# Attention of a language-model tower: value projection by token through DRAM, quartered key mixing, and a deferred output product

## The diff under test

The values are projected for two pairs at once, with the activations as the stationary operand, so that they leave TensorE by token instead of by channel. They are written to a DRAM tensor and read back in the tilings that the products need: for local pairs three shifted copies, for pairs with sorting the own and the mixed values. This replaces the transposes of values on TensorE and their copies on ScalarE. The tokens of the normalised activations are reordered (16 apart) when they are stored. Sums over buckets are taken of the activations, once for each sequence, and four small matmuls project them. The mixing matrix of the keys is no longer block-diagonal over 128 rows: each 64x64 quarter of the array works on its own. The values are mixed by four matmuls of 512 columns. The mixing of the next pair stands ahead of this pair's product with the values, and the output product of a pair follows the scores of the next. ScalarE alone reads the mixed keys and values. Weights come in three separate transfers, and the loops over pairs are written out.

```diff
-    w_stage = sb("w_stage", [P, 4, D])
-    w_hi = sb("w_hi", [P, 3, DC, P], F32R)
-    w_lo = sb("w_lo", [P, 3, DC, P], F32R)
...
+    w_stage = sb("w_stage", [P, 2, D])
+    wo_stage = sb("wo_stage", [P, D])
+    wv_stage = sb("wv_stage", [P, DC * D])
+    w_hi = sb("w_hi", [P, 2, DC, P], F32R)
+    w_lo = sb("w_lo", [P, 2, DC, P], F32R)
...
+    wv_hi = sb("wv_hi", [P, DC, D], F32R)
+    wv_lo = sb("wv_lo", [P, DC, D], F32R)
...
-    v_t = sb("v_t", [P, SEQ + 2 * BK])
-    v_by_t = sb("v_by_t", [P, SEQ])
     k_bk = sb("k_bk", [P, BK // 2, P])
-    v_bk = sb("v_bk", [P, BK // 2, P])
-    v_tok = [sb(f"v_tok{i}", [P, ST, P]) for i in range(2)]
...
+    v_two = sb("v_two", [P, 2, ST, P])
...
+        def shifted_values(i):
+            for dest, at, which in ((v_by_tile[0], 0, 0), (k_bk, BK, 0), (v_by_tile[1], 2 * BK, 1)):
+                by_tile = own_rows[i % 2, at:at + SEQ].rearrange("(t p) c -> p t c", p=P)
+                for half in (slice(0, ST // 2), slice(ST // 2, ST)):
+                    sp.dma_start(dest[:, half], by_tile[:, half]).then_inc(v_moved[which], 16)
+        def write_own():
+            for ab in range(2):
+                sp.dma_start(own_rows[ab, BK:BK + SEQ].rearrange("(p m) c -> p m c", m=ST), v_two[:, ab]).then_inc(v_written, 16)
+        def write_mixed(n):
+            sp.wait_ge(mix_read, n * 8 + 8)
+            sp.dma_start(mixed_rows.rearrange("(p m) c -> p m c", m=ST), v_mixed[:]).then_inc(mixed_written, 16)
...
+        def read_values(i):
+            by_tile = own_rows[i % 2, BK:BK + SEQ].rearrange("(t p) c -> p t c", p=P)
+            for half in (slice(0, ST // 2), slice(ST // 2, ST)):
+                sp.dma_start(v_by_tile[0][:, half], by_tile[:, half]).then_inc(v_moved[0], 16)
+        def read_mixed(i):
+            sp.wait_ge(mixed_written, (sort_number(i) + 1) * 16)
+            by_tile = mixed_rows.rearrange("(t p) c -> p t c", p=P)
+            for half in (slice(0, ST // 2), slice(ST // 2, ST)):
+                sp.dma_start(v_by_tile[1][:, half], by_tile[:, half]).then_inc(v_moved[1], 16)
...
+            if with_values(i):
+                sp.wait_ge(v_read, (nxt // 2) * 8 + 8)
+                if nxt + 2 < N:
+                    sp.wait_ge(wv_ready, nxt // 2 + 1)
+                    sp.dma_start(wv_stage[:], io["wv"][(nxt // 2 + 1) % (PAIRS // 2)]).then_inc(wv_loaded, 16)
+                for w in range(2):
+                    sp.wait_ge(v_moved[w], moved_by(i, w))
+                write_own()
+            if mixes(nxt):
+                sp.wait_ge(v_moved[1], moved_by(i, 1))
+                write_mixed(sort_number(nxt))
+            sp.wait_ge(pv_done, units_before(nxt))
+            sp.wait_ge(v_written, written_by(nxt // 2))
+            if mixes(nxt):
+                read_values(nxt)
+                read_mixed(nxt)
+            else:
...
-        def turn(n, local, first, last):
-            for c in range(first, last):
-                if c >= 4:
-                    pe.wait_ge(turned_read[local], n * PER[local] + max(c - 3, 4))
...
+        def project_values(d):
+            pe.wait_ge(wv_ready, d + 1)
+            for j in range(8):
+                if j >= 4:
+                    pe.wait_ge(v_read, d * 8 + (j - 3))
+                elif 2 * d % PAIRS == 0:
+                    pe.wait_ge(xn_ready, (2 * d // PAIRS + 1) * SG)
+                    pe.wait_ge(y_ready, (2 * d // PAIRS + 1) * SG)
+                elif is_local(2 * d - 1):
+                    pe.wait_ge(proj_read, 2 * d * 8 + (j + 5))
+                else:
+                    pe.wait_ge(turned_read, sort_number(2 * d) * 4 + (j + 1))
+                for k in range(2):
+                    m = 2 * j + k
+                    for kc in range(DC):
+                        ys = [y[:, kc, m * P:(m + 1) * P] for y in (y_hi, y_lo)]
+                        mm = passes(ring[:, j % 4, k * D:(k + 1) * D], ys, (wv_hi[:, kc, :], wv_lo[:, kc, :]), kc == 0, kc == DC - 1)
+                mm.then_inc(v_done, 1)
...
+        def bucket_sums(i):
+            n = sort_number(i)
+            pe.wait_ge(y_summed, (i // PAIRS + 1) * SG)
+            pe.wait_ge(w_ready, i + 1)
+            if is_local(i - 1):
+                pe.wait_ge(att_ready, i * 4)
+            else:
+                pe.wait_ge(s_read, units_before(i))
+            for kind in range(2):
+                for kc in range(DC):
+                    mm = pe.matmul(quad[:, 3, kind * NB:(kind + 1) * NB], w_stage[:, kind, kc * P:(kc + 1) * P], y_sum[:, kc, :],
+                                   start=(kc == 0), stop=(kc == DC - 1))
+            mm.then_inc(sums_done, 1)
...
-                for unit in range(4):
-                    src = (k_bk, v_bk)[unit // 2]
-                    count = held(pe, n * 4 + (unit - 1) if unit >= 2 else i * 4 + 1)
...
-                    for m in range(8):
-                        for r in range(2):
-                            at = (m % 4) * P
-                            mm = pe.matmul(quad[r * DH:(r + 1) * DH, (unit % 2) * 2 + m // 4, at:at + P],
-                                           src[:, (unit % 2) * 8 + m, r * DH:(r + 1) * DH], r_diag[:, r, :], start=True, stop=True)
-                    mm.then_inc(mix_done, 1)
-                for read in mix_read:
...
+        def mix(i):
+            n = sort_number(i)
+            pe.wait_ge(r_two_done, n + 1)
+            for k in range(2):
+                tr = pe.transpose(quad[:, 3, (2 + k) * P:(3 + k) * P], r_two[:, k, :], ident[:])
+            tr.then_inc(r_turned, 1)
+            pe.wait_ge(turned_read, n * 4 + 4)
+            for half in range(2):
+                pe.wait_ge(r_ready, n * 2 + half + 1)
+                for m in range(8):
+                    for h in range(2):
+                        for r in range(2):
+                            rows = slice(h * NB, (h + 1) * NB)
+                            mm = pe.matmul(quad[r * DH:(r + 1) * DH, half * 2 + h, m * NB:(m + 1) * NB],
+                                           k_bk[rows, half * 8 + m, r * DH:(r + 1) * DH], r_t[rows, r * NB:(r + 1) * NB], start=True, stop=True)
+                mm.then_inc(mix_done, 2)
+            pe.wait_ge(v_read, (i // 2) * 8 + 8)
+            for r in range(2):
+                for half in range(2):
+                    pe.wait_ge(mix_read, n * 8 + (r * 2 + half + 1))
+                    mm = pe.matmul(quad[:, r * 2 + half, :].rearrange("p (m c) -> p m c", c=DH), r_wide[:, r].rearrange("p u h -> p (u h)"),
+                                   v_two[:, i % 2, half * 8:half * 8 + 8, r * DH:(r + 1) * DH], start=True, stop=True)
+                    mm.then_inc(mix_done, 1)
...
+                if mixes(i + 1) and not local:
+                    pe.wait_ge(mix_read, sort_number(i + 1) * 8 + 6 + 2 * u)
...
+        project(0, 1)
+        for i in range(N):
+            nxt, local = i + 1, is_local(i)
+            scores(i, 0)
+            scores(i, 1)
+            if i:
+                out(i - 1)
+            if local:
+                scores(i, 2)
+                scores(i, 3)
+                project(nxt, 0)
+                attend(i, (0,))
+                project(nxt, 1)
+                attend(i, (1,))
+                if with_values(i):
+                    project_values(nxt // 2)
+                attend(i, (2, 3))
+                if mixes(nxt):
+                    bucket_sums(nxt)
+                    turn(nxt)
+                    logits(nxt)
+                    mix(nxt)
+                continue
+            if mixes(nxt):
+                bucket_sums(nxt)
+                project(nxt, 0)
+                logits(nxt)
+                project(nxt, 1)
+                turn(nxt)
+                if with_values(i):
+                    project_values(nxt // 2)
+                mix(nxt)
+            elif nxt < N:
+                normalise(nxt // PAIRS)
+                project_values(nxt // 2)
+                project(nxt, 0)
+                project(nxt, 1)
+            attend(i, (0, 1))
+        out(N - 1)
...
+        for i in range(N):
+            nxt, local = i + 1, is_local(i)
+            less_maximum(i, 0)
+            if i:
+                add_out(i - 1, 0, 8)
+            less_maximum(i, 1)
+            if nxt < N and nxt % PAIRS == 0:
+                normalise(nxt // PAIRS)
+            probabilities(i, 0)
+            if mixes(nxt) and not local:
+                sorting(sort_number(nxt))
+            probabilities(i, 1)
+            if local:
+                for u in (2, 3):
+                    less_maximum(i, u)
+                for u in (2, 3):
+                    probabilities(i, u)
+            if nxt < N and nxt % PAIRS == 0:
+                add_bias(nxt // PAIRS)
+            low_attended(i)
+            if mixes(nxt) and local:
+                sorting(sort_number(nxt))
+        add_out(N - 1, 0, 8)
```

More of the change, by code:

```diff
@@ L716, in attention @@
     y_ready = sem("y_ready")
+    y_summed = sem("y_summed")
     bias_added = sem("bias_added")
```

(184 more changed lines are left out.)

547 lines of the change are left out of this document (259 added, 288 removed).

## What the kernel has to compute

```
h = tok_tower(x)                       # six layers of linear mixing and feed-forward
h = h + attn(layernorm(h)) 
h = h + experts(layernorm(h))

# attn: b = 2 sequences, t = 2048 tokens, d = 256, 16 heads of 64,
# the first 4 heads local, the other 12 with sorting, 64 buckets of 32 tokens
q = heads(x @ w_q);  k, v = split(x @ w_kv);  k, v = heads(k), heads(v)
# local heads: each bucket attends to itself and its two neighbours (96 keys)
dots = einsum('bnie,bnje->bnij', blq, look_around(blk)); mask the ends
local_out = softmax(dots) @ look_around(blv)
# heads with sorting
feats = concat([bq.sum(2), bk.sum(2)], -1)          # sums over each bucket
R = softmax(relu(einsum('bud,bdv->buv', feats, W)))  # 64 x 64
bk_r = einsum('buv,bvtd->butd', R, bk)               # keys mixed over buckets
bv_r = einsum('buv,bvtd->butd', R, bv)               # values mixed over buckets
dots2 = einsum('buie,buje->buij', bq, concat([bk_r, bk], 2)) * dh ** -0.5
sink_out = softmax(dots2) @ concat([bv_r, bv], 2)    # 64 keys for each query
out = merge(local_out, sink_out) @ w_out + b_out
```

## Where the time went without the edit

| | value |
|---|---|
| time, median of 3 runs (lowest to highest) | 3061.31 us (3059.88 to 3065.31) |
| the profiled execution's own time | 3062.67 us |
| its span in the trace | 3060.9 us |
| granted TensorE clock, mean over the span | 0.96 |
| busy over the span: matmuls, VectorE, ScalarE, GpSimd | 2831.1, 1995.7, 1548.1, 659.5 us |
| data moved by DMA over the span | 86.87 MB |

### Profiler output for the unedited kernel

One profiled execution on the slowest core, in us unless ns is written; L12 is line 12 of the kernel. 1 busy time (PEld: TensorE's weight loads), 2 busy tenths in 40 slices (PEclk: granted clock), 3 DMA queues, 4 the chain that ended last, 5 costly groups with the idle time before them and its releaser, 6 DMA issues. The chain is left out here.

```text
span 3060.9 us, 56814 instructions
## 1 busy us (share of the span) xinstructions
PE 2831.1 (92%) x21302; PEld 2463.7 (80%) x21302; DVE 1995.7 (65%) x3190; ACT 1548.1 (51%) x2565; POOL 659.5 (22%) x526
## 2 busy tenths in 40 slices
PE   5999999999999999968999977899996999999997
PEld 4788888888888888856788766787885888899997
DVE  3577777777777777775767664876676434455452
ACT  1556655555665555645455544455543423355542
POOL 4111111111111111130201100111012144135443
PEclk8999999999999999978999998999997799999998
DMA  7100000000000000000000000000001212133331
GB/s 166 56 11 10 11 10 11 10 10 8 10 10 10 10 10 10 7 14 1 17 9 8 15 8 9 9 9 15 8 8 49 66 37 40 41 98 94 92 91 25
DMA packets 55482, 86.87 MB, mean 28 GB/s; under 512 B 8839, under 2 KB 35310, under 8 KB 55368
## 3 DMA queue, kind: packets, MB, share of 16 engines
q1 hardware_dynamic: 32816, 62.31, 6.4%
q0 software_dynamic: 16560, 16.89, 3.8%
q10 hardware_dynamic: 5992, 6.12, 0.6%
HBM read 62.30 MB, written 28.27 MB: 30 GB/s over the span
## 5 line engine op out<-in xcount | busy, mean ns | idle before, releaser
L309 ACT ACTIVATE t_h<-t_ps_h,t_b 128x512 f32<-128x512 f32 x384 | 266.0, 693 | 475.0 <-issue 392.0
L584 DVE TENSOR_TENSOR t_h_lo<-t_h,t_h_hi 128x512 fp32r<-128x512 f32 x384 | 264.7, 689 | 138.5 <-ACT t_h_hi L310 137.4
L423 PE MATMUL t_ps_h<-t_a_hi,t_w_hi 128*128 128x512 f32 x768 | 313.9, 409 | 12.3 <-ACT t_h_hi L310 10.5
L424 PE MATMUL t_ps_h<-t_a_hi,t_w_lo 128*128 128x512 f32 x768 | 301.4, 392 | 0.0
L436 PE MATMUL t_ps_y<-t_h_hi,t_w_hi 128*128 128x512 f32 x768 | 300.8, 392 | 0.0
L437 PE MATMUL t_ps_y<-t_h_hi,t_w_lo 128*128 128x512 f32 x768 | 299.6, 390 | 0.0
L310 ACT ACTIVATE t_h_hi<-t_ps_h,t_b 128x512 fp32r<-128x512 f32 x384 | 264.3, 688 | 0.0
L1694 PE MATMUL e_ps<-e_f_hi,e_w_hi 128*128 (+2 forms) x704 | 251.6, 357 | 0.0
L1695 PE MATMUL e_ps<-e_f_lo,e_w_hi 128*128 (+2 forms) x704 | 249.0, 354 | 0.0
L1696 PE MATMUL e_ps<-e_f_hi,e_w_lo 128*128 (+2 forms) x704 | 249.0, 354 | 0.0
L428 PE MATMUL t_ps_h<-t_a_lo,t_w_hi 128*128 128x512 f32 x768 | 237.4, 390 | 0.0
(11 more groups left out here) (273 smaller groups left out, 6918.3 us busy)
## 6 DMA issues: line engine op xcount, KB each, us to landing
e_w_stage<-in_we SPq DMA_DIRECT2D x64, 384.0 KB, 3.1
t_w_stage<-in_wf SPq DMA_DIRECT2D x56, 256.0 KB, 2.6
a_w_stage<-in_wa SPq DMA_DIRECT2D x17, 512.0 KB, 3.5
rows_for<-t_fill ACTq DMA_DIRECT2D x5, 910.0 KB
e_xr<-rows_for SPq DMA_DIRECT2D x7, 650.0 KB
out<-e_ht SPq DMA_DIRECT2D x8, 512.0 KB, 3.2
out<-e_yo POOLq DMA_DIRECT2D x8, 512.0 KB
t_a<-in_wqo SPq DMA_DIRECT2D x6, 512.0 KB, 5.6
```

The lines of the kernel that those rows point to most:

```text
L309: act.activation(h32[:, m % 2, :], ps_h[:, m % 2, :], ACT.Relu, bias=b1[:, l, m:m + 1])
L423: pe.matmul(ps_h[:, m % 2, :], w1(w_hi, par, kc, m), a_hi[:, b, kc, :], start=(kc == 0), stop=False)
L424: pe.matmul(ps_h[:, m % 2, :], w1(w_lo, par, kc, m), a_hi[:, b, kc, :], start=False, stop=False)
L584: dve.tensor_tensor(h_lo[:, m, :], h32[:, m % 2, :], h_hi[:, m, :].bitcast(F32), ALU.subtract).then_inc(h_lo_ready, 1)
```

## A guess before measuring

The prediction took TensorE to bound the attention: 102 us from 12 pairs with sorting (8.5 us each) plus 21 us from four local pairs, less 12 us idle, gave 111 us saved, so 2950 us, range 2900 to 3005 us.

## On the chip

The edit saved 2.4% of the run time.

The changed kernel takes 2989.38 us (median of 4 runs, 2987.76 to 2992.61) against 3063.27 us: the ratio is 0.9761, with a 95% interval of 0.9744 to 0.9778. That is 73.9 us less, and it lies inside the predicted range of 2900 to 3005 us; the predicted gain was 111 us. The profiled execution took 2989.66 us, and its span in the trace is 2987.9 us.

What follows compares the result with a forecast made beforehand.

Steps and rivals of the forecast that it cites:

- TensorE bounds, and fewer transposes give 5.8 us a pair: Attention: TensorE's matmuls are busy 861 of 995 us; each pair with sorting loses 48 of 64 transposes, 5.8 us.
- Mixing falls from 7.4 to 3.6 us: Pairs with sorting: keys in quarters and four wide value matmuls take about 1.8 us each, so 3.8 us go.
- The value projection costs 0.6 us more a pair: Value projection on TensorE: same columns but twice as many weight loads, about 0.6 us more for each pair.
- Sums and extra transposes cost 0.5 us: Pairs with sorting: the bucket sums and extra transposes add 0.5 us on TensorE.
- Period of 56.2 us before: Old attention: 56.2 us from one sorting pair's mixing to the next, from five starts between 1529.0 and 1753.9 us.
- Idle time grows by 1 us in each pair with sorting, and the transfers do not bind: Attention: the new order adds 12 us idle in all; DMA share is 0.03, with about 30 us a pair to hide transfers.
- The other matmuls take what they took: Attention: scores, products with the values and output products got no term in the predicted sum, a change of 0.
- The four local pairs give 21 us: Local pairs: each loses all 48 transposes and pays 0.6 us, saving 5.2 us each, 21 us.
- The way to the other side: the round trip or the chain from logits to mixing exposed for 12 us in each pair: Values' DRAM round trip or logits-to-mixing chain costs 12 us beyond savings in 12 pairs, about 3095 us; slower had chance 0.06.

## Review

### Why the prediction was right in direction and too high by half

The main cause of the measured gain is that TensorE bounds the attention and lost work there: 48 of 64 transposes in each pair with sorting. With TensorE's 48 transposes put back alone, the new kernel rose from 2989.4 to 3048.8 us, 59 us of the 74 us gained. The gain exists only together with the new order: with the product with the values put ahead of the next pair's mixing again, the kernel took 3067.9 us, as much as the old one. The two figures do not add; without the order the shorter work is filled by waits. (This run's order is not that of the old kernel either, where the previous output product and the transposes stood between the product and the mixing.)

The whole stage can be divided by work, if each TensorE instruction is given the time from its start to the next start, less the wait before the next. The forecast's terms, for 16 pairs of which 12 are with sorting, then stand beside what was measured (us, rounded):

| part of the attention | forecast | before | after | change |
|---|---|---|---|---|
| transposes | -93 | 136.2 | 49.6 | -86.6 |
| mixing of keys and values | -46 | 86.5 | 73.1 | -13.4 |
| projections of q, k and v | +10 | 290.7 | 279.3 | -11.4 |
| bucket sums and the small matmuls of the sorting | +6 | 9.4 | 19.9 | +10.5 |
| waits and pauses | +12 | 131.7 | 140.3 | +8.6 |
| scores, products with the values, output products | 0 | 338.6 | 355.8 | +17.2 |
| sum | -111 | 993.1 | 918.1 | -75.0 |

The steps of the prediction, each in turn:

- **TensorE bounds, and fewer transposes give 5.8 us a pair.** Right, and slightly high: 48 transposes took 5.24 us when added, and the stage lost 86.6 us of transposes where 93 us were forecast.
- **Mixing falls from 7.4 to 3.6 us.** This step failed, and it is the term that was mis-sized most. The price of "0.115 us for each 128 columns" is 3.69 us over the 32 calls that mixed the values of a pair before. But those calls work at half width, 128*64 in the trace, and the four calls of 512 columns that were priced with it work at full width, 128*128. Both stand in the trace as two rows a call, and a row's 128 columns take 0.055 us at width 64 and 0.113 us at width 128, from start to start. The four wide calls so take 3.6 us (1674.20 to 1677.83 in the trace after) and not 1.8 us: they save nothing against the old mixing of the values. The keys in quarters take 2.0 us, near the 1.8 us forecast. In the pair from which these times are, the mixing fell from 7.2 to 5.7 us, so the term is 1.5 us and not 3.8 us. Over all 12 pairs it gave 13.4 us where 46 us were forecast: 32 us less, while the whole forecast was 37 us too high.
- **The value projection costs 0.6 us more a pair.** It cost less: for two pairs it takes 11.6 us (1712.83 to 1724.43), so 5.8 us a pair, where 24 matmuls of 512 columns take 5.65 us (1656.63 to 1662.28). All projections together became 11.4 us shorter, where the forecast had 10 us more.
- **Sums and extra transposes cost 0.5 us.** The sums alone are 0.8 us (1655.82 to 1656.63), eight rows in the trace for four calls.
- **Period of 56.2 us before.** A misreading: 1753.9 us was the start of the last matmul of the fifth mixing, not of its first. The mixings started 55.4 us apart. The savings were not worked out from it, so the sum did not suffer.
- **Idle time grows by 1 us in each pair with sorting, and the transfers do not bind.** The size came near, 8.6 us where 12 us were forecast, but by luck. Ordinary waits fell by 14 us (131.5 to 117.4 us in the stage), and 22.9 us of pauses came that the prediction had not looked for. The one product that waited for a transfer lost 7.9 us, which seemed to bear out that the transfers do not bind. But the read-back of the values runs at 290 GB/s during the scores, and TensorE then pauses. With the values hardly moved, the kernel took 2952.6 us, 36.8 us less. With the same bytes moved after the scores, it took 2964.0 us, 25.3 us less, and the pauses fell to 3.2 us. The prediction looked for a product that waits for its values and not for what else the transfers hold up.
- **The other matmuls take what they took.** The sum left them out without a reason. Scores, products with the values and output products took 17.2 us longer for the same work. A part of it is the clock behind a pause: after the longest pause, 4.63 us, the granted clock was 0.50 over the next 2.3 us and 0.80 over the 5.6 us after them.
- **The four local pairs give 21 us.** Their 192 transposes went, yet the stage outside the ten periods (from the start of one pair's mixing to that of the next, five in each sequence) got 2.6 us longer, and the periods 77.6 us shorter. This does not place the miss, since work moved: two products with the values (7.2 us each) and the values of two pairs (5.8 us each) stood in the periods before and stand outside them after, 26 us in all. Without that the periods gained about 52 us of 75 us forecast, and the rest 23 us of the 36 us forecast (21 us for the local pairs, 15 us for the two other pairs with sorting). Part of what is missing in the rest is that the values of two pairs are projected ahead of the first scores, where TensorE comes from a low clock: 13.7 us, the first 7.4 us of them at a granted clock of 0.67. From the first transpose to the first scores it is 12.6 us longer (64.2 us against 51.5 us). Another part is the wait of 7.9 us for the first transfer. At the end the last pair's product waits 11 us for its softmax, as before, but now the previous pair's product and output product also stand behind the last mixing: 7.5 us more.
- **The way to the other side: the round trip or the chain from logits to mixing exposed for 12 us in each pair.** It did not come. TensorE waited 9.2 us for the mixing weights in all 12 pairs together, 5.7 us for the matrix they come from, and for a transfer only once. (The 3095 us given for it are 12 times 12 us on top of the forecast 2950 us.)

The ten periods became 7.8 us shorter each. The transposes give 5.5 us of this and the mixing 1.0 us, the waits 0.2 us (40.5 us in ten periods before and 38.5 us after, 20.4 us of it pauses), the products that moved outside 1.6 us and the projections 1.1 us. Against this stand 0.8 us of sums, 0.6 us in the output products and 0.4 us in the scores.

The two rivals of the new cost were told apart. Many small packets were not it: the same bytes in long rows gave 2991.8 us and 17.5 us of pauses in the scores, where there had been 16.8 us. Nor does the volume slow TensorE wherever it falls, since moving it behind the scores set 25.3 us of the 36.8 us free. The traces show that TensorE runs out of instructions. In the scores it goes through 256 matmuls and as many weight loads in 5.7 us, in the projections through one pair of these every 0.227 us, and the pauses fell where instructions follow fastest and the DMA engines were full. The trace shows instructions arriving through a DMA queue of their own: 83 packets and 1.36 MB in the attention, 16.4 KB each. TensorE ran about 21000 matmuls and weight loads there, 253 for each packet. The Trainium skill, in "Runtime: NRT & Kernel Launch", section "Instruction fetch mechanics", says that an engine's instructions are refilled in blocks of 16 KiB through a DMA queue that the sequencer drives, and that this cost is mostly hidden. On the blocks the trace agrees; that it is hidden does not hold in these scores.

The single packets bear this out. Eleven of the twelve pauses, 22.7 of the 22.9 us, end 1.3 to 1.7 us after such a packet has landed. In the longest one TensorE stood from 1991.10 us; the packet, with 2821 others of the data's queue between 1991 and 1996 us, moved from 1993.14 to 1994.29 us, and the matmuls went on at 1995.73 us:

```profile
q1 hardware_dynamic: 2821, 1.45, 110.0%
q8 instruction: 1, 0.02, 1.4%
```

With the values read after the scores, the two pauses that are left end 1.4 us after a packet too. So it is instructions that TensorE lacks in a pause. The packet itself took 1.15 us, which is the median of all 83; what is late is its start. That the full DMA engines hold this start back follows only from the runs that moved or shrank the transfers, and no view shows where it waits.

One part of the change bears on this. The kernel before kept the five periods of a sequence in a hardware loop, and the change writes them out. The blocks fetched in the stage rose from 44 to 83. Between 1570 and 1800 us the old kernel fetched no block of instructions at all, and the new one fetched 26 in the same stretch. These are the queues before and after:

```profile
q1 hardware_dynamic: 1152, 2.36, 3.0%
```

```profile
q1 hardware_dynamic: 24112, 22.28, 31.2%
q8 instruction: 26, 0.43, 0.8%
```

The old kernel's only pause in the stage was 0.2 us. What the new order would take with the loop kept, no run shows.

Slow VectorE and ScalarE instructions, some of which fall in the same stretches, come without the transfers too: the subtraction of the maximum, 1.22 us in the median, has a longest of 2.70 us with the transfers and 2.99 us almost without them; ScalarE's reading of the scores, 1.03 us in the median, has 2.56 and 2.39 us.

With the output product put directly behind its pair's product with the values, the kernel took 3004.9 us. So deferring it is worth 15.5 us, most of it by keeping the next pair's bucket sums from waiting for the bank of the scores, 12.3 us in ten pairs.

### What to carry to other kernels

Where one engine bounds a stage, price a removed operation by adding it back to the trace's rows, and price a new operation from rows of the same width, counting the rows that one call becomes: an f32 matmul was two here and a transpose one, and a matmul of half width took half the time. When products are reordered to use time that became free, test the order by itself, since it can decide whether the saved work shows at all. And place large transfers where the bounding engine runs few, long instructions; that they arrive in time for their reader does not mean that they are free. Writing a loop out has a price too: here it raised the blocks of instructions fetched in the stage from 44 to 83. And before blaming a piece of a stage for a miss, check that it holds the same work before and after.

### What the runs showed of the hardware

- Reading 2 MB back at about 290 GB/s stopped TensorE in the middle of a run of matmuls without any wait, for up to 4.63 us at a time:

```profile
1986.84 4.26 PE L1277 MATMUL a_quad<-a_keys,a_q_t 64*32 64x64 f32 x187 [0.69 <-ACT a_k_bk L1038]
1995.73 2.08 PE L1277 MATMUL a_quad<-a_keys,a_q_t 64*32 64x64 f32 x69 [4.63 <-issue]
```

- In eleven of twelve such pauses a 16.4 KB packet of the instruction queue landed 1.3 to 1.7 us before TensorE went on. While pairs ran in a hardware loop, no such packet came in 230 us (1570 to 1800 us of the kernel before).
- The pause of 4.63 us cost time behind it too, as the granted clock (third number from the end) shows:

```profile
1995.70:1998.00 2.30, 2.27 (x70) 2.06 (x70) 0.00 (x0) 0.15 (x1) 0.00 (x0) 0.50 1.11 287
1998.00:2003.60 5.60, 5.60 (x20) 4.46 (x21) 3.71 (x6) 1.82 (x2) 0.00 (x0) 0.80 0.09 22
```

- Rows of 4 KB instead of 512 bytes hardly made the reads faster: the median read of 512 KB of own values landed after 5.0 us instead of 5.6 us.
- A wait of 3.9 us in an otherwise full TensorE was followed by a stretch at a granted clock of 0.58, so a wait cost about 2.6 us again in the 64 matmuls behind it (6.33 us against 3.7 us).
